# Four output staging buffers instead of two in a two-half transformer block's down-projection

### Which function is being tuned?

```python
def reference(u, ...):
    # a diagonal state-space layer of 32 complex channels, between two layernorms
    x = u + _layernorm(_attn_ref(_layernorm(u)))
    # a gated feed-forward layer with 8-bit weights, between two layernorms
    x = x + _layernorm(_ffn_ref(_layernorm(x)))
    return x

def _ffn_ref(x, wq_gate, s_gate, wq_up, s_up, wq_down, s_down):
    def _qlinear(x, wq, scale):            # HID = 5632, DIM = 2048
        W = (wq.astype(float32) - 128.0) * scale[:, None]
        return einsum('bsd,hd->bsh', x, W)
    gate = silu(_qlinear(x, wq_gate, s_gate))
    up = _qlinear(x, wq_up, s_up)
    return _qlinear(gate * up, wq_down, s_down)
```

### Which lines change?

The two staging buffers become four in the first half (X = 0). The two new ones lie at 60 and 62 KB of the SBUF arena; the first of them is the memory of us_s1, the scaled up-product of the gate and up stage. A drain's multiplication then waits for the store of four tiles earlier instead of two. The stores signal on four semaphores, two of which are shared with the earlier stores of x1. At the start of the second half VectorE waits for the store of tile 6 of the last column group before it reuses us_s1, and the readback of ysp waits for the last four stores. In the second half tiles 6 and 7 keep the two old buffers.

```diff
--- before.py
+++ after.py
@@ -197,6 +197,7 @@
     bret_bf = vbf(198.25, 512)
     bimt_bf = vbf(199.25, 512)
     ystage = [vf32(200.25, 512), vf32(202.25, 512)]
+    ystage4 = ystage + [vf32(60, 512), vf32(62, 512)]
     ln4stats = vf32(204.25, 192)
     h2buf = vbf(205, 1024)
 
@@ -335,18 +336,22 @@
                 for ti in range(8):
                     if X == 1 and (ti < 6 or dg == 3):
                         continue
-                    par = (dg * 8 + ti) % 2
+                    k = dg * 8 + ti
                     C.wait(q, f"ys_{X}_{dg}_{ti}")
+                    if X == 0:
+                        src = ystage4[k % 4][:, :]
+                        skey = ("d_yw", "d_yw2", "d_x1w", "d_x1w2")[k % 4]
+                    else:
+                        src = ystage[ti - 6][:, :]
+                        skey = "d_yw" if ti == 6 else "d_yw2"
                     C.inc(q.dma_start(
                         y_spill[ti * 128:(ti + 1) * 128,
-                                dg * 512:(dg + 1) * 512],
-                        ystage[par][:, :]),
-                        "d_yw" if par == 0 else "d_yw2", 16,
-                        mark=f"dyw_{X}_{dg}_{ti}")
+                                dg * 512:(dg + 1) * 512], src),
+                        skey, 16, mark=f"dyw_{X}_{dg}_{ti}")
             if X == 0:
                 C.wait(q, "s2f_0_3_7")
-                C.wait(q, "dyw_0_3_6")
-                C.wait(q, "dyw_0_3_7")
+                for lt in (4, 5, 6, 7):
+                    C.wait(q, f"dyw_0_3_{lt}")
                 for ti in range(8):
                     if ti >= 2:
                         C.wait(q, f"ln4apply_0_{ti-2}")
@@ -1132,6 +1137,8 @@
                     C.wait(v, "dxnw_7")
                     C.wait(v, f"dx1w_{NT-2}")
                     C.wait(v, f"dx1w_{NT-1}")
+                if X == 1 and hb == 0:
+                    C.wait(v, "dyw_0_3_6")
                 if X == 1 and hb % 5 == 4 and hb // 5 < 8:
                     tail_tile(0, hb // 5)
                 C.wait(v, f"s1mm_{X}_{hb}")
@@ -1161,15 +1168,15 @@
                     C.wait(v, f"s2f_{X}_{dg}_{ti}")
                     if X == 0:
                         k = dg * 8 + ti
-                        if k >= 2:
-                            pk = k - 2
+                        if k >= 4:
+                            pk = k - 4
                             C.wait(v, f"dyw_{X}_{pk // 8}_{pk % 8}")
-                        dst = ystage[par][:, :]
+                        dst = ystage4[k % 4][:, :]
                     elif ti < 6 or dg == 3:
                         dst = ybig[ti][:, dg * 512:(dg + 1) * 512]
                     else:
                         if dg == 0:
-                            C.wait(v, f"dyw_0_3_{ti}")
+                            C.wait(v, f"dyw_0_3_{ti - 2}")
                         else:
                             C.wait(v, f"dyw_1_{dg-1}_{ti}")
                         dst = ystage[ti - 6][:, :]
```

### What does the profiler show before the change?

The page is one execution under the profiler, slowest core; times in us unless marked ns, Lnnn a source line. Parts: engine busy times, 40 slices in busy tenths (PEclk is TensorE's granted clock), DMA queues, the critical chain, the costliest instruction groups (busy, mean ns, idle before and its releaser), DMA issues.

```text
span 2681.6 us, 26372 instructions; the slowest of 8 cores (2669.3 to 2681.6 us)
## 1 busy us (share of the span) xinstructions
PE 2109.8 (79%) x10668; PEld 1024.0 (38%) x10668; DVE 760.2 (28%) x1412; ACT 497.0 (19%) x465; POOL 126.7 (5%) x238
## 2 busy tenths in 40 slices
PE   1556233432999999999977969999999999999980
PEld 0455212221444444444423424444444444433330
DVE  5666676674111111111011012122222121011114
ACT  1444203233100000001322110000000003122201
POOL 1000000001000000000000000000000000000000
PEclk9877655565999999999988989999999999999995
DMA  2444024454122222123322121333333323121216
GB/s 64 138 148 156 16 63 126 126 139 143 63 79 79 79 79 79 67 76 149 106 96 92 48 106 52 137 126 126 126 126 115 115 101 133 44 95 73 82 46 219
DMA packets 51579, 270.20 MB, mean 101 GB/s; under 512 B 6146, under 2 KB 6146, under 8 KB 34818
## 3 DMA queue, kind: packets, MB, share of 16 engines
q0 software_dynamic: 30528, 146.81, 15.4%
q1 hardware_dynamic: 20356, 117.51, 13.3%
q10 hardware_dynamic: 576, 4.19, 0.4%
HBM read 151.58 MB, written 47.71 MB: 74 GB/s over the span
## 4 chain that ended last, share of the span: by engine, by line
PE 75%; DVE 13%; DMA 5%; issue 4%; ACT 2%; DVEq 0%; SPq 0%; POOL 0%; ACTq 0%; POOLq 0%
PE pA L746 11%; PE pA L783 11%; PE pB L746 11%; PE pA L756 11%; PE pD L756 6%; PE pB L783 6%; PE pC L756 6%; PE pD L783 3%; PE pC L783 3%; DMA ysp<-arena 2%; DVE arena L931 2%; DVE arena L1090 1%; DMA out<-arena 1%; DVE arena L1077 1%; DVE arena L1071 1%
## 5 line engine op out<-in xcount | busy, mean ns | idle before, releaser
L783 PE MATMUL pA<-arena 128*128 128x512 bf16 x1408 | 373.1, 386 | 53.5 <-DVE arena L1180 50.1
L746 PE MATMUL pA<-arena 128*128 128x512 bf16 x1408 | 315.0, 382 | 19.8 <-DMA arena<-wu 14.1
L756 PE MATMUL pA<-arena 128*128 128x512 bf16 x1408 | 311.1, 379 | 0.0
L746 PE MATMUL pB<-arena 128*128 128x512 bf16 x1408 | 311.1, 379 | 0.0
L783 PE MATMUL pB<-arena 128*128 128x512 bf16 x704 | 215.7, 387 | 15.3 <-DVE arena L1180 15.3
L783 PEld LDWEIGHTS pA<-arena 128*128 128x128 bf16 x1408 | 139.2, 99 | 230.0 <-issue 71.8
L746 PEld LDWEIGHTS pA<-arena 128*128 128x128 bf16 x1408 | 138.7, 99 | 189.0 <-issue 25.8
L1144 DVE TENSOR_SCALAR arena<-pA,arena 128x512 bf16<-128x512 f32 x88 | 62.0, 747 | 496.5 <-PE pA L756 484.6
L695 PE MATMUL pA<-arena 32*128 32x512 bf16 x64 | 39.4, 616 | 207.4 <-DVE arena L1090 136.8
L756 PEld LDWEIGHTS pA<-arena 128*128 128x128 bf16 x1408 | 137.8, 98 | 166.0
L1176 DVE TENSOR_TENSOR arena<-pA,arena 128x512 f32<-128x512 f32 x32 | 21.8, 683 | 632.5 <-PE pA L783 601.1
(11 more groups left out here) (202 smaller groups left out, 1716.2 us busy)
## 6 DMA issues: line engine op xcount, KB each, us to landing
arena<-wg POOLq DMA_DIRECT2D x88, 512.0 KB, 3.5
arena<-wu POOLq DMA_DIRECT2D x88, 512.0 KB, 4.2
arena<-u SPq DMA_DIRECT2D x32, 1024.0 KB, 6.9
arena<-wd POOLq DMA_DIRECT2D x16, 1408.0 KB, 6.0
arena<-wd POOLq DMA_DIRECT2D x8, 2816.0 KB, 11.0
arena<-uprev SPq DMA_DIRECT2D x16, 1024.0 KB, 5.9
x1sp<-arena SPq DMA_DIRECT2D x16, 1024.0 KB, 6.3
arena<-x1sp SPq DMA_DIRECT2D x16, 1024.0 KB, 9.7
```

Of the source, the lines that this page charges most:

```text
L746: C.inc(t.matmul(gps[tg], wgbuf[par][:, kt * 128:(kt + 1) * 128], xnt[:, kt * TH + tg * 512: kt * TH + (tg + 1) * 512], start=(kt == 0), s ...
L756: C.inc(t.matmul(ups[tg], wubuf[par][:, kt * 128:(kt + 1) * 128], xnt[:, kt * TH + tg * 512: kt * TH + (tg + 1) * 512], start=(kt == 0), s ...
L783: C.inc(t.matmul(PS2[ti], Hbuf[:, hb * TH + ti * 128: hb * TH + (ti + 1) * 128], wsrc[:, wof * 512:(wof + 1) * 512], start=(hb == 0), stop ...
```

### How long did it take before?

| what | value |
|---|---|
| time before, median of 2 runs | 2682.84 us (2682.74 to 2682.94) |
| profiled execution: time, and span of its slowest core | 2683.12 us, 2681.6 us |
| PE / DVE / ACT / POOL busy | 79% / 28% / 19% / 5% of the span |
| chain that ended last, by engine | PE 75%, DVE 13%, DMA 5%, issue 4% |
| DVE L1176 idle until a store (ysp<-arena) landed, 14 times | 39.6 us |
| PE idle until DVE L1180, from 1270 to 1700 us (first half) | 64.6 us |
| PE idle until DVE L1180, from 1700 us on (second half) | 19.8 us |
| fetch of wd_hi (arena<-wd, 2816.0 KB), issue to landing | 11.0 us |

### What was predicted before the run?

In the first half TensorE is bound at each column-group change by VectorE's drain, and the drain by its stores. Savings of 3 x 5.3 + 1.1 = 17 us gave 2666 us, range 2657 to 2676 us.

### Faster or slower?

New time over old: 0.9933, so faster.

The changed kernel takes 2665.78 us (median), against 2682.9 us for the kernel before in the same comparison: a ratio of 0.9933, with a 95% interval of 0.9922 to 0.9943. That is 18 us less (15 to 21), faster by 0.7%.

A forecast was written before the change was run, and what follows sets the result against it.

The forecast's parts named there:

- The held store stays as it was: First-half drain beside the wd_hi fetch: tile 1's store still takes 12.38 us; tile 5 now waits for it, from 1367.14.
- The feared collision: First-half column-group changes: stores of tiles 2 and 3 delay tile 1's store and one another over 5.3 us; 2685 us.
- What is left after it: First-half drain after the held store: three tiles instead of five, 4.2 us instead of 9.5, TensorE's last bank 5.3 us earlier.
- The third drain taken like the first two: Third change of column group in the first half: 5.3 us saved, the figure of the first two taken over.
- The last column group of the half, 1.1 us: After the first half's last group no big fetch runs; only a 1.08 us wait goes, as the gate product needs four tiles.
- All of it reaches the end: TensorE is the chain behind these points, so all 17 us reach the end; new second-half waits should cost nothing.
- The fetch as the reason for the slow store: First-half drain: tile 1's store takes 12.38 us because it shares the DMA engines with the fetch of wd_hi.
- the larger gain of about 40 us: First-half drains: if stores of tiles 1 to 3 got through before the fetch, drains of 11.2 us each, 2643 us.

### Why was the prediction right?

The main cause: at each of three changes of column group in the first half, VectorE's drain of eight PSUM tiles sets when TensorE may go on, and the drain was stopped by a store to DRAM that lands only when a 2816 KB weight fetch beside it is through, about 14 us after the drain's start. With four staging buffers five tiles instead of three are drained ahead of that point, and the later ones no longer wait for each other's stores. Over all eight cores a drain went from 24.3 to 18.6 us, three of them by 17.0 us together, and the kernel became 18 us faster (0.9933, 0.9922 to 0.9943).

- **The held store stays as it was: right.** The forecast let the tile behind the held store start at the same moment as before. Over the cores it started 13.8 us after the drain's start before and 14.0 us after. The feared collision, more stores beside the fetch holding one another back by more than 5.3 us, cost 0.2 us as a mean and 0.8 us in the first drain.
- **What is left after it: right.** The forecast was 4.2 us instead of 9.5 us, three tiles at 1.40 us instead of five with waits. Measured were 4.6 instead of 10.5 us as a mean, and 4.25 instead of 9.5 us in the first two drains of the slowest cores. The gain of 5.7 us a drain (5.3 foretold) has two parts of nearly equal size: two more tiles at 1.4 us each are drained while the store is held, and some 3 us of short waits for the later stores are gone (10.5 - 5 x 1.4 = 3.5 us of waits before, 4.6 - 3 x 1.4 = 0.4 us after). With three buffers, the size between, the held tile started at the same 14.0 us, a drain took 20.4 us and the kernel 2672 us (0.9958).
- **The third drain taken like the first two: right in size.** Its mean fell from 25.3 to 19.6 us, by 5.7 us. The forecast took the number over without looking at what runs there, and four further transfers of 512 KB stand behind the fetch; with the change the stores of tiles 1 to 4 landed about 2 us apart beside them on the slowest core. What follows the held tile took 5.3 us in this drain and 4.3 us in the other two, but before the change it was longer here as well, 10.9 against 10.5 and 10.0 us. That the gain came out alike is partly luck.
- **The last column group of the half, 1.1 us: right.** The four tiles that TensorE needs there took 5.7 instead of 6.9 us.
- **All of it reaches the end: right.** The span outside these drains is 2596.8 us before and 2597.2 us after, and the new waits at the start of the second half show nowhere. TensorE's clock does not enter: the time from a drain's end to the next drain's start, as a mean over the cores, was 75.5 us before and 75.7 us after.
- **The fetch as the reason for the slow store: shown.** With the fetch issued after the drain and two buffers kept, the waits of 7 to 8 us were gone and the kernel took 2662 us (0.9921); with four buffers and the late fetch a drain took 11.4 us, nearly VectorE's own 11.2 us, and the kernel 2645 us (0.9860). So the larger gain of about 40 us that the forecast named as possible is there, but needs the fetch moved and not the buffers alone: the drain of the changed kernel still stands 7 us above the 11.2 us that VectorE needs.
- **How the store is held: partly open.** Splitting the fetch into four transfers, with packets of a quarter, made no difference that the times show (0.9994, 0.9982 to 1.0006): the first held store got through sooner, and the next one landed only with the fetch's last quarter. In the kernel before, the DMA engines moved 103 packets of the fetch and none of the store in 7 of the 12.38 us that the store took; only then did both move. So the store's time is mostly a wait for its first packet and not the sharing of the engines packet by packet. What ends that wait was not found.

The Trainium skill says on the page DMA: Bandwidth & Descriptors, section Issuing engines are not separate DMA queues, that transfers started from different engines run on the same 16 DMA engines and interleave. The trace agrees in both: a 256 KB store from SyncE's queue took 2.35 us by itself and 12.38 us beside GpSimd's fetch, and at the end of that fetch packets of the two queues moved in the same 3 us, after 7 us in which only the fetch's did.

### What carries over to other kernels?

When a drain waits for its own stores, look for the one store that is held and ask what moves beside it; then count the tiles that are left behind it. More buffers remove only those tiles and the short waits (18 us here with four, 11 us with three), while delaying a prefetch removed the hold itself (21 us with two buffers, 38 us with four). The delay was free because TensorE needs these weights only about 38 us into the column group (22 blocks of eight matmuls at 0.216 us), and ScalarE's 9.59 us of work on them still fitted in between. In size the two add up here, 5.7 and 7.3 us a drain against 12.9 us together. That is no rule, for they partly take away the same short waits: beside the late fetch the two added buffers had only such waits left to hide, 5.6 us of them a drain.

### What did the runs show of the hardware that had not been expected?

- A 256 KB store with no transfer of its own core beside it did not always take the 2.3 to 2.4 us seen at the ends of the drains: 3.39, 4.32 and 4.98 us occur with the fetch moved away. With two buffers that made a drain 17.0 us on average instead of the 14.8 us reckoned from the fastest stores. The mean of a core's three drains went from 15.9 us on core 2 to 18.3 us on core 5. The cause was not looked for.
- Beside a fetch of 2816 KB from another queue, a 256 KB store waited 8.3 us for its first packet, against 0.8 us by itself; in 7 us of this the DMA engines were 96% busy with the fetch alone. With the fetch in four transfers, and packets a quarter as large, it was 5.1 and 5.5 us, for two stores one after the other.
- When five fetches were queued, stores issued behind all of them moved packet for packet with the later ones (420 against 432 packets in 5.8 us).
- A fetch in four transfers of 704 KB instead of one of 2816 KB, with 576 instead of 144 packets, moved the same bytes and left a drain 1.1 us shorter (24.3 and 23.2 us).
